# Pairwise feature products: eight row slots and loads five tiles ahead become twelve slots and seven tiles ahead

### What does this kernel compute?

```python
def reference(r_sparse_features, r_dense_features):
    # sparse (16384, 3328) f32, dense (16384, 128) f32
    _IU, _JU = np.triu_indices(26, k=1)
    emb = sparse_features.reshape(B, 26, 128)
    gram = jnp.einsum('bfd,bgd->bfg', emb, emb)
    interactions = gram[:, _IU, _JU]           # 325 pairs
    return jnp.concatenate([sparse_features, interactions, dense_features], axis=1)   # (16384, 3781)
```

### Which lines change?

row_buf gets twelve slots, with twelve initial loads. SyncE issues the load of tile t + 7 behind the store of tile t, after the store of tile t - 5 has landed. Since 128 is not a multiple of twelve, the engines' loops run over ten groups of twelve tiles, and a rest of eight follows: as straight code on SyncE, VectorE and ScalarE, as a conditional inside the loop on TensorE (by quartets of tiles) and GpSimd. Semaphores that belong to slots are now twelve instead of eight.

```diff
--- before.py
+++ after.py
@@ -9,8 +9,9 @@
 P = 128
 QUAD = 32
 NQUAD = P // QUAD
-SLOTS = 8
-AHEAD = 5
+SLOTS = 12
+AHEAD = 7
+QUARTET = 4
 BANK = 512
 CHUNKS = 8
 
@@ -24,8 +25,12 @@
     pairs = NF * NL // 2
     row_w = sparse_w + pairs
     tiles = batch // P
-    groups = tiles // SLOTS
-    assert out.shape[1] == row_w + dense_w and tiles % SLOTS == 0 and NF <= QUAD
+
+    whole = tiles // SLOTS
+    rest = tiles % SLOTS
+    groups = whole + 1
+    assert out.shape[1] == row_w + dense_w and NF <= QUAD
+    assert rest % QUARTET == 0 and SLOTS % QUARTET == 0 and 0 < rest and AHEAD <= SLOTS
 
     first_pair = [f * NL - f * (f - 1) // 2 for f in range(NL)]
 
@@ -103,20 +108,22 @@
                 sp.dma_start(out_t[g * SLOTS + u][:, 0:row_w], row_buf[:, u, :]).then_inc(stored[u], 16)
                 sp.dma_start(out_t[g * SLOTS + u][:, row_w:], dense_t[g * SLOTS + u]).then_inc(dense_copied, 16)
 
-            def group(g, first=False, last=False):
-                for u in range(SLOTS):
+            def group(g, n, first=False, last=False):
+                for u in range(n):
                     store(g, u)
-                    if not (first and u + AHEAD < SLOTS or last and u + AHEAD >= SLOTS):
+
+                    if not (first and u + AHEAD < SLOTS or last and g * SLOTS + u + AHEAD >= tiles):
                         load(g, u + AHEAD)
 
             for u in range(SLOTS):
                 load(0, u, first=True)
-            group(0, first=True)
-            with sp.Fori(1, groups - 1) as g:
-                group(g)
-            group(groups - 1, last=True)
+            group(0, SLOTS, first=True)
+            with sp.Fori(1, whole - 1) as g:
+                group(g, SLOTS)
+            group(whole - 1, SLOTS, last=True)
+            group(whole, rest, last=True)
             for u in range(SLOTS):
-                sp.wait_ge(stored[u], 16 * groups)
+                sp.wait_ge(stored[u], 16 * (whole + (u < rest)))
             sp.wait_ge(dense_copied, 16 * tiles)
 
         @block.tensor
@@ -148,24 +155,25 @@
                             last = nc.tensor.matmul(at, emb_t[:, q, i, :], emb_t[:, q, i, 0:NL], start=True, stop=True)
                     last.then_inc(gram_done, 1)
 
-            QUARTET = SLOTS // 2
+            per_group = SLOTS // QUARTET
             pe.wait_ge(ident_ready, 1)
             turn(0, 0)
             with pe.Fori(0, groups) as g:
-                with pe.Fori(0, 2) as b:
-                    with pe.Fori(0, QUARTET) as s:
-                        products(g * SLOTS + b * QUARTET + s)
-
-                        for hi in range(2):
-                            with pe.If(b == hi):
-                                for lo in range(QUARTET):
-                                    u = hi * QUARTET + lo + 1
-                                    with pe.If(s == lo):
-                                        if u < SLOTS:
-                                            turn(g, u)
-                                        else:
-                                            with pe.If(g < groups - 1):
-                                                turn(g + 1, 0)
+                with pe.Fori(0, per_group) as b:
+                    with pe.If(g * per_group + b < tiles // QUARTET):
+                        with pe.Fori(0, QUARTET) as s:
+                            products(g * SLOTS + b * QUARTET + s)
+
+                            for hi in range(per_group):
+                                with pe.If(b == hi):
+                                    for lo in range(QUARTET):
+                                        u = hi * QUARTET + lo + 1
+                                        with pe.If(s == lo):
+                                            if lo < QUARTET - 1:
+                                                turn(g, u)
+                                            else:
+                                                with pe.If(g * per_group + b < tiles // QUARTET - 1):
+                                                    turn(g + u // SLOTS, u % SLOTS)
 
         @block.vector
         def _(dve):
@@ -183,10 +191,10 @@
                 src = gram_ps[:, :, 0:PER_BANK * NL].rearrange("g h (q f) -> g f h q", q=PER_BANK)
                 nc.vector.transpose(gram_rows[u % 2][:, :, :], src).then_inc(gram_read, 1)
 
-            def group(g, last):
-                for u in range(SLOTS):
+            def group(g, n, last):
+                for u in range(n):
                     turn_blocks(g, u)
-                    if not (last and u == SLOTS - 1):
+                    if not (last and u == n - 1):
                         gather(g, u + 1)
 
             dve.sem_inc(gram_read, START)
@@ -195,9 +203,9 @@
             nc.vector.memset(emb_t[:, :, :, NF:], 0.0).then_inc(zeroed, 1)
             dve.wait_ge(zeroed, 1)
             gather(0, 0)
-            with dve.Fori(0, groups - 1) as g:
-                group(g, False)
-            group(groups - 1, True)
+            with dve.Fori(0, whole) as g:
+                group(g, SLOTS, False)
+            group(whole, rest, True)
 
         @block.scalar
         def _(act):
@@ -208,17 +216,17 @@
                     dst, src = chunk_views(c)
                     nc.scalar.copy(dst, src).then_inc(gathered[c % TBANKS], 1)
 
-            def group(g, last):
-                for u in range(SLOTS):
-                    if not (last and u == SLOTS - 1):
+            def group(g, n, last):
+                for u in range(n):
+                    if not (last and u == n - 1):
                         gather(g, u + 1)
 
             for i in range(2):
                 act.sem_inc(gathered[2 * i + 1], START)
             gather(0, 0)
-            with act.Fori(0, groups - 1) as g:
-                group(g, False)
-            group(groups - 1, True)
+            with act.Fori(0, whole) as g:
+                group(g, SLOTS, False)
+            group(whole, rest, True)
 
         @block.gpsimd
         def _(pool):
@@ -228,15 +236,20 @@
             pool.wait_ge(zeroed, 2)
             nc.gpsimd.affine_select(out=ident[:], in_=ident[:], compare_op=ALU.not_equal, fill=1.0,
                                     base=0, pattern=[[-1, P]], channel_multiplier=1).then_inc(ident_ready, 1)
+            def pack(g, u):
+                pool.wait_ge(gram_read, START + g * SLOTS + u + 1)
+                pool.sem_inc(pack_begun, 1)
+                for f in range(NL):
+                    at = sparse_w + first_pair[f]
+                    last = nc.gpsimd.tensor_copy(row_buf[:, u, at:at + NL - f], gram_rows[u % 2][:, f, f + 1:NF])
+                last.then_inc(packed[u % 2], 1)
+
             with pool.Fori(0, groups) as g:
-                for u in range(SLOTS):
-                    pool.wait_ge(gram_read, START + g * SLOTS + u + 1)
-                    pool.sem_inc(pack_begun, 1)
-                    for f in range(NL):
-                        at = sparse_w + first_pair[f]
-                        last = nc.gpsimd.tensor_copy(row_buf[:, u, at:at + NL - f],
-                                                     gram_rows[u % 2][:, f, f + 1:NF])
-                    last.then_inc(packed[u % 2], 1)
+                for u in range(rest):
+                    pack(g, u)
+                with pool.If(g < whole):
+                    for u in range(rest, SLOTS):
+                        pack(g, u)
 
 
 _OUT = (16384, 3781)
```

### What does the profiler show before the change?

One profiled execution on the slowest core, in us unless ns is written; L12 is line 12 of the kernel. 1 busy time (PEld: TensorE's weight loads), 2 busy tenths in 40 slices (PEclk: granted clock), 3 DMA queues, 4 the chain that ended last, 5 costly groups with the idle time before them and its releaser, 6 DMA issues.

```text
span 1193.7 us, 81562 instructions
## 1 busy us (share of the span) xinstructions
PE 785.7 (66%) x36096; PEld 742.5 (62%) x36096; DVE 366.4 (31%) x513; ACT 344.0 (29%) x641; POOL 436.8 (37%) x3206
## 2 busy tenths in 40 slices
PE   3777766666676766666666666666766666666762
PEld 3677666666666766665656665656666666565762
DVE  1333333232333323333223332232322323333331
ACT  2233322332332323233222332222322223322330
POOL 1344433433433333343333433333433343334332
PEclk8899999999999889999988988898888999999887
DMA  9799999999999999999999999999999999999974
GB/s 392 304 392 410 422 421 423 422 422 423 423 423 420 415 383 407 406 397 397 383 403 379 382 390 374 394 408 380 389 379 393 406 389 389 385 405 391 377 324 191
DMA packets 55305, 466.03 MB, mean 390 GB/s; under 512 B 6144, under 2 KB 22528, under 8 KB 22528
## 3 DMA queue, kind: packets, MB, share of 16 engines
q1 hardware_dynamic: 55296, 465.92, 97.5%
HBM read 226.49 MB, written 247.79 MB: 397 GB/s over the span
## 4 chain that ended last, share of the span: by engine, by line
DMA 70%; PE 16%; POOL 5%; issue 3%; DVE 2%; ACT 1%; SPq 1%; POOLq 0%; DVEq 0%
DMA row_buf<-sparse_dram 46%; DMA out_dram<-row_buf 25%; PE turned_ps L135 9%; PE gram_ps L148 6%; POOL row_buf L237 5%; DVE gram_rows L184 2%; ACT emb_t L209 1%; SPq L104 0%; SPq L103 0%; SPq L99 0%; POOLq L234 0%; DVEq L182 0%; POOLq L48 0%; SPq L98 0%
## 5 line engine op out<-in xcount | busy, mean ns | idle before, releaser
L237 POOL COPY row_buf<-gram_rows 128x25 f32<-128x25 f32 (+24 forms) x3200 | 436.1, 195 | 740.9 <-DVE gram_rows L184 740.9
L135 PE MATMUL turned_ps<-ident,row_buf 128*128 128x128 f32 x3328 | 468.8, 308 | 254.1 <-DMA row_buf<-sparse_dram 240.9
L135 PEld LDWEIGHTS turned_ps<-ident,row_buf 128*128 128x128 f32 x3328 | 437.5, 161 | 266.8 <-issue 266.8
L209 ACT COPY emb_t<-turned_ps 128x384 f32<-128x384 f32 (+1 forms) x640 | 342.8, 551 | 827.3 <-PE turned_ps L135 820.8
L148 PEld LDWEIGHTS gram_ps<-emb_t 128*32 128x32 f32 x32768 | 305.0, 109 | 165.5 <-issue 163.7
L148 PE MATMUL gram_ps<-emb_t 128*32 128x25 f32 x32768 | 317.0, 193 | 135.1 <-ACT emb_t L209 121.0
L178 DVE COPY emb_t<-turned_ps 128x384 f32<-128x384 f32 (+1 forms) x384 | 235.5, 634 | 374.8 <-PE turned_ps L135 363.1
L184 DVE STREAM_TRANSPOSE gram_rows<-gram_ps 128x800 f32<-128x800 f32 x128 | 130.2, 1017 | 433.5 <-PE gram_ps L148 433.5
L209 ACT ACT_TABLE_LOAD x1 | 1.3, 1283 | 0.9 <-PEq L250 0.9
L195 DVE MEMSET emb_t<- 128x768 f32 x1 | 0.7, 698 | 1.3 <-PEq L250 1.3
L229 POOL TENSOR_SCALAR_AFFINE_SELECT ident<-ident 128x128 f32<-128x128 f32 x1 | 0.3, 292 | 1.1 <-DVE emb_t L195 1.1
## 6 DMA issues: line engine op xcount, KB each, us to landing
out_dram<-row_buf SPq DMA_DIRECT2D x128, 1826.5 KB, 29.1
row_buf<-sparse_dram SPq DMA_DIRECT2D x128, 1664.0 KB, 31.7
out_dram<-dense_dram SPq DMA_DIRECT2D x128, 64.0 KB
```

Of the source, the lines that this page charges most:

```text
L135: last = nc.tensor.transpose(at, row_buf[:, u, f * D:(f + 1) * D], ident[:, :])
L209: nc.scalar.copy(dst, src).then_inc(gathered[c % TBANKS], 1)
L237: last = nc.gpsimd.tensor_copy(row_buf[:, u, at:at + NL - f], gram_rows[u % 2][:, f, f + 1:NF])
```

### What were the times without the change?

| | |
|---|---|
| time, median of 3 runs (lowest to highest) | 1200.86 us (1192.99 to 1200.95) |
| profiled execution: its own time, its span | 1195.51 us, 1193.7 us |
| share of the span: TensorE, VectorE, ScalarE, GpSimd | 66%, 31%, 29%, 37% |
| mean granted TensorE clock | 0.916 |
| transfers | 466.03 MB, mean 390 GB/s; the queue of loads and stores 97.5% of the 16 transfer engines |

### What was predicted before the run?

The prediction took the transfers to bound the kernel. From about 1200 us it took 6 us at the start, 4 at the end and 3 for smoother landing, giving 1187 us, range 1166 to 1204.

### Faster or slower?

The edit cost 0.79% of the run time.

The changed kernel took 1207.83 us (median of 6 runs, 1204.52 to 1210.56) against 1200.9 us: ratio 1.0079, 95% interval 1.0046 to 1.0111. It is slower by 0.8% (the two medians alone are 0.6% apart), where 1187 us had been forecast. One execution of the kernel before took 1497.62 us, far above its others, and is left out of the ratio. The profiled execution took 1208.86 us, its span is 1207.1 us. The traced execution of the kernel before was a quick one (1195.51 us against its median of 1200.9), so the two traces differ by 13.4 us where the medians differ by 7 us.

A forecast was written before the change was run, and what follows sets the result against it.

The forecast's parts named there:

- The gain at the start: Between 30 and 60 us, about 7 us of transfer time go unused; twelve initial loads were to win 6 us.
- The gain at the end: Of 22 us transfer time unused at the end, loads issued two tiles earlier were to win 4 us.
- The body: Where transfer share is 1.0, deeper queues only lengthen time to landing; smoothing in the second 600 us might win 3 us.
- uneven landing: Possible contributor to the later 386 against 423 GB/s; two more tiles of lead smooth some: 6 us, half counted.
- The other side: More stores and loads mixed in flight hold the rate at 386 GB/s from the start: 1218 us; slower by over 1%: 0.12.
- within 1%: Outcome bracket for the whole kernel's time, chance 0.38, beside faster by over 1% 0.50 and slower by over 1% 0.12.

### Why was the prediction wrong?

The main cause of the loss is the lead of the loads. With the lead put back from seven tiles to five, and the twelve slots, twelve initial loads and new groups kept, the kernel took 1190.3 us, 0.9936 (0.9905 to 0.9968) of the time before; with the lead of seven it took 1207.8 us, 1.0079 (1.0046 to 1.0111). The lead alone thus costs 1.0079 / 0.9936 = 1.4%, some 17 us, and hides a gain of 0.6% that the rest of the change brings. The times inside the run that follow are from one traced execution of each kernel; the one of the kernel before was quick (1195.5 us), so the traces of before and after lie 13.4 us apart, the medians 7 us.

- **The gain at the start (6 us counted): it came, at about that size.** The hole in the transfers moved from 30 to 60 us (7 us unused) to 60 to 90 us (4.5 us), as the thirteenth load went out at 79.9 us and not near 70 us. Each transfer is shared by sixteen transfer engines and lands in sixteen parts; at the first 3 MB of an engine's share the last of the parts was 6.8 us ahead of before, the eighth 3.2 us. With the lead at seven but only eight initial loads the kernel took 1216.6 us, 1.4% over before. With the lead at five the whole kernel is 8 us faster than before (1190.3 against 1198.6 us on the same chip), but the traces do not put this down to the start alone: the last landing was 3 us ahead at 3 MB, 1 us behind from 6 to 14 MB, and 7 us ahead at 26 MB.
- **The gain at the end (4 us counted): did not come.** Transfer time left unused after 1140 us: 21.8 us before, 21.7 us after. The sixteen parts of the last store landed 7.8 us apart before and 17.0 us apart after, and the share of the transfer engines in those last 17.6 us of the span was 0.06, one sixteenth (0.05 in the last 8.3 us before): one engine still works off its queue alone. The earlier loads did not shorten that.
- **The body (3 us gain counted): the step that failed.** It said that where the transfer share already stands at 1.0, a deeper queue only lengthens the time to landing, and that two more tiles of lead may even smooth the slow second half. Instead, one of the sixteen engines, the one that ends last, became slower with the lead of seven. Against the kernel before it lost 20.3 us: 17.7 us between its 3rd and 14th MB and 2.6 us behind that. Against the kernel with the lead at five it lost 5.4 us from 3 to 6 MB, 8.3 us to 14 MB and 9.7 us from there to the end. It needed 9.80 us for a load and a store between 120 and 240 us, where it needed 9.04 us before and 9.37 us with the lead at five, so nearly half of that early slowing comes with the twelve slots and initial loads and not with the lead. It reached its full lag behind the other fifteen at about 270 us instead of 366 us (394 us with the lead at five). The 300 to 450 us stretch moved 394 GB/s against 413; with the lead at five it is 413 again.
- **What hid it.** The share and GB/s of a stretch are means over sixteen engines. They stood at 1.01 and 420 GB/s between 150 and 300 us after the change (1.01 and 423 before), while one engine was already falling back faster. The fall from 423 to 386 GB/s, which the prediction left as "uneven landing", comes when this engine's lag has reached its limit of 22 to 23 us and all sixteen go at its pace: the unevenness was named, but it was taken for something that a deeper queue smooths. It is one engine that is slower than the others until then. The longer lead slowed that engine and left the others as they were: from 3 to 6 MB the last landing needed 118.6 us before and 128.1 us after, the eighth of the sixteen 113.3 and 113.7 us.
- **The other side** (the low rate spreads to the early, fast stretch, 1218 us) went the right way and came in part: the low rate spread from about 400 us back to about 300 us, while the stretch from 150 to 300 us kept its 420 GB/s. The range ended at 1204 us, below the 1207.8 us measured; a loss of 0.8% lies in the bracket "within 1%", which had been given 0.38.

What was ruled out: GpSimd's loop body of twelve tiles is fetched again in each round (57 instruction packets against 5). The kernel before with a body of sixteen tiles had 41 such packets and took 0.9968 of before, and the changed kernel with a body of two tiles had 5 and took 1.0186. A limit of about three stores in flight, with the lead at seven, left the time at 1.0083, which leaves the loads in flight and not the stores.

What stays open: why the lagging engine itself moves its bytes more slowly when more loads are queued, why its lag stops at 22 to 23 us, and where the 0.6% of the twelve slots at a lead of five comes from (before, SyncE waited 65 times, 68.9 us in all, for a store before it could issue a load; with twelve slots, at a lead of five or seven, it never did). The traces show that the lag and the span go together (over eight kernels, but for one near tie, the sooner the lag reaches 20 us, the longer the span: 394 us with 1187.4 us, 366 with 1193.7, 270 with 1207.1, 248 with 1216.9 and 1218.2). They also show SyncE's store issue taking 2.13 us in the median with the lead at seven and 0.35 us with the lead at five. Neither is shown to be the mechanism, and a lead of four or six was not run.

### What carries over to other kernels?

When the transfers bound a kernel, more slots and more lead are two things. Change and measure them one at a time: here twelve slots at the old lead gained 0.6%, and two more tiles of lead cost 1.4%. The waits of the compute engines do not tell how far to go: TensorE waited 240.9 us for loads before and 214.0 us after, in the slower kernel. What did tell, in every kernel with the lead at seven, was the issue of the stores, 0.35 us before and over 2.1 us in the median after. The loads' issues are a weaker sign, as they took 1.9 us before already, and so is a chain that runs through the issuing engine: with about three stores in flight that engine's share of it was 8% instead of 69%, and the loss was the same. Look at the sixteen landings of one transfer before trusting a mean share, since the engine that lands last sets the end.

TensorE's waits for loads, before and after (us in total, times, longest):

```profile
PE turned_ps L135 <- DMA row_buf<-sparse_dram: 240.9, 110, 7.7
...
PE turned_ps L142 <- DMA row_buf<-sparse_dram: 214.0, 96, 8.3
```

### What was not expected of the hardware?

- One of the sixteen transfer engines lags throughout: 15.7 us behind the fifteenth at tile 40 of the kernel before, with a limit of 22 to 23 us at eight slots and at twelve. (The Trainium skill, "DMA: Bandwidth & Descriptors", section "Latency and other measured facts", says that two of the sixteen, 7 and 15, are usually slower in traces. As a best guess it ties this to the descriptor rings of transfers that GpSimd issues. The transfers here are issued by SyncE, and their landings show one engine that lags, without its number.)
- Instruction fetches take time of a transfer engine, 0.31 us for 8192 bytes, by the landings on an engine other than the lagging one; 36 more of them did not slow the kernel (0.9968).
- A loop body of two tiles with the slot picked by a register in GpSimd's 25 copies of a tile made the kernel 0.6% slower (1.0059, 1.0039 to 1.0080), with GpSimd 36% busy.
